# Two rounds of transposes through one PSUM bank, two banks for the attention outputs, and a deeper pipeline in a window attention

## What was changed

The transposed probabilities go through one bank in two rounds of four transposes, each copied by ScalarE on its own; the freed bank is a second one for the attended outputs, used in turn. `prob` has three buffers. The outputs are computed three steps behind the scores (two before), the projection and the residual add four (three before). The projection multiplies 98 columns at once, both images f, into one bank. The order of the work in a step is changed on every engine, and the plan of the norms moves some units to other slots.

```diff
--- before.py
+++ after.py
@@ -402,20 +402,20 @@
         sq = [sb(f"sq{i}", [P, 2, HALF]) for i in range(2)]
         lnv = [sb(f"lnv{i}", [P, 2, HALF]) for i in range(2)]
         rstd = [sb(f"rstd{i}", [P, 2, HALF]) for i in range(2)]
-        prob = [sb(f"prob{i}", [PAIR, 2, 2, QH * TOK]) for i in range(2)]
+        prob = [sb(f"prob{i}", [PAIR, 2, 2, QH * TOK]) for i in range(3)]
         mx = [sb(f"mx{i}", [PAIR, 2 * NH]) for i in range(2)]
         probT = [sb(f"probT{i}", [PAIR, NH, PAIR]) for i in range(2)]
         den, lden, rden = ([sb(f"{n}{i}", [P, 4 * TOK]) for i in range(2)] for n in ("den", "lden", "rden"))
         oT = [sb(f"oT{i}", [P, 4 * TOK]) for i in range(2)]
 
         ps_s = pb("ps_s", [P, 2, 512])
-        ps_t = pb("ps_t", [P, 2, 512])
+        ps_t = pb("ps_t", [P, 512])
         ps_n = pb("ps_n", [P, 2, 512])
         ps_v = pb("ps_v", [P, 512])
-        ps_o = pb("ps_o", [P, 512])
+        ps_o = pb("ps_o", [P, 2, 512])
         OUT = slice(0, 4 * TOK)
         DENOMINATORS = [16 + r % 16 for r in range(32)]
-        SCORES, PROJ = slice(0, 2 * QH * TOK), slice(2 * QH * TOK, 2 * QH * TOK + TOK)
+        SCORES, PROJ = slice(0, 2 * QH * TOK), slice(2 * QH * TOK, 2 * QH * TOK + PAIR)
         FIRST_HALF, SECOND_HALF = slice(0, HALF), slice(HALF, 2 * HALF)
 
         eps_set = sem("eps_set")
@@ -433,7 +433,7 @@
         def banks(u):
 
             idle = u.row == 0 if u.which == 1 else u.row == NW - 1
-            return ps_t if idle and u.half == 1 else ps_n
+            return ps_o if idle and u.half == 1 else ps_n
 
         def variant(s):
             if not b:
@@ -450,7 +450,7 @@
                 def scores(s):
                     pe.wait_ge(bd_ready, 2 * s + 2)
                     wait(pe, biased, s)
-                    wait(pe, x_ready, s - 3)
+                    wait(pe, x_ready, s - 4)
                     for f in range(2):
                         for h in range(2):
                             r = slice(C * h, C * h + C)
@@ -461,12 +461,10 @@
 
                 def project(s):
                     pe.wait_ge(o_ready, s + 1)
-                    pe.wait_ge(biased, min(s + 4, U))
+                    pe.wait_ge(biased, min(s + 5, U))
                     wait(pe, x_ready, s)
                     for i in range(2):
-                        for f in range(2):
-                            x = 2 * i + f
-                            last = nc.tensor.matmul(ps_s[C * i:C * i + C, f, PROJ], wt(b, "pT"), oT[s % 2][:, x * TOK:(x + 1) * TOK], start=True, stop=True)
+                        last = nc.tensor.matmul(ps_s[C * i:C * i + C, 0, PROJ], wt(b, "pT"), oT[s % 2][:, i * PAIR:(i + 1) * PAIR], start=True, stop=True)
                     last.then_inc(p_ps, 1)
 
                 def values(s):
@@ -478,25 +476,25 @@
                                                 fold.v[:], start=True, stop=True)
                     last.then_inc(v_ps, 1)
 
-                def transpose_probs(s):
+                def transpose_probs(s, h):
                     pe.wait_ge(exp_ready, s + 1)
-                    wait(pe, t_ready, s)
+                    wait(pe, t_ready, 2 * s + h)
+                    pairs = prob[s % 3][:].rearrange("p h f (j k) -> p (h f j) k", k=PAIR)
+                    for x in range(4):
+                        last = nc.tensor.transpose(ps_t[0:PAIR, x * PAIR:(x + 1) * PAIR], pairs[:, 4 * h + x, :], con("ident")[0:PAIR, 0:PAIR])
+                    last.then_inc(t_ps, 1)
+
+                def attend(s):
+                    pe.wait_ge(t_ready, 2 * s + 2)
+                    pe.wait_ge(v_ready, s + 1)
+                    wait(pe, o_ready, s - 1)
                     if s == 0:
                         pe.wait_ge(k_ready, 2)
-                    pairs = prob[s % 2][:].rearrange("p h f (j k) -> p (h f j) k", k=PAIR)
-                    for x in range(8):
-                        last = nc.tensor.transpose(ps_t[0:PAIR, x // 4, x % 4 * PAIR:(x % 4 + 1) * PAIR], pairs[:, x, :], con("ident")[0:PAIR, 0:PAIR])
-                    last.then_inc(t_ps, 1)
-
-                def attend(s):
-                    pe.wait_ge(t_ready, s + 1)
-                    pe.wait_ge(v_ready, s + 1)
-                    wait(pe, o_ready, s)
                     for x in range(4):
                         for h in range(2):
                             for j in range(2):
                                 at = 32 * (2 * h + j)
-                                last = nc.tensor.matmul(ps_o[at:at + 32, x * TOK:(x + 1) * TOK], v_bd[s % 2][:, 4 * x + 2 * h + j, :, :].rearrange("p z e -> p (z e)"),
+                                last = nc.tensor.matmul(ps_o[at:at + 32, s % 2, x * TOK:(x + 1) * TOK], v_bd[s % 2][:, 4 * x + 2 * h + j, :, :].rearrange("p z e -> p (z e)"),
                                                         probT[s % 2][:, 4 * h + 2 * (x % 2) + j, x // 2 * TOK:(x // 2 + 1) * TOK], start=True, stop=True)
                     last.then_inc(o_ps, 1)
 
@@ -505,7 +503,7 @@
                         wait(pe, xn_ready, u.n)
                         wait(pe, k_ready, u.made)
                     elif u.which == 2:
-                        pe.wait_ge(t_ready, U)
+                        pe.wait_ge(o_ready, U)
                     if u.which == 2:
                         pe.wait_ge(x_ready, NW * (u.row + 1))
                     for y, y0, ny in window_pieces(b, u.row):
@@ -554,16 +552,18 @@
                 for s in range(FIRST, LAST):
                     if live(s):
                         scores(s)
+                    if live(s - 3):
+                        attend(s - 3)
+                    if live(s - 2):
+                        transpose_probs(s - 2, 1)
+                    norms(s, 0)
                     if live(s - 1):
                         values(s - 1)
-                    if live(s - 2):
-                        attend(s - 2)
-                    norms(s, 0)
-                    if live(s - 3):
-                        project(s - 3)
+                    if live(s - 4):
+                        project(s - 4)
+                    norms(s, 1)
                     if live(s - 1):
-                        transpose_probs(s - 1)
-                    norms(s, 1)
+                        transpose_probs(s - 1, 0)
                     norms(s, 2)
 
             @block.scalar
@@ -573,13 +573,13 @@
 
                 def exponential(s):
                     act.wait_ge(shifted, s + 1)
-                    e = prob[s % 2][:].rearrange("p h f x -> p (h f x)")
+                    e = prob[s % 3][:].rearrange("p h f x -> p (h f x)")
                     nc.scalar.activation(e, e, ACT.Exp).then_inc(exp_ready, 1)
 
-                def copy_probs(s):
-                    act.wait_ge(t_ps, s + 1)
+                def copy_probs(s, h):
+                    act.wait_ge(t_ps, 2 * s + h + 1)
                     wait(act, o_ps, s - 1)
-                    nc.scalar.activation(probT[s % 2][:].rearrange("p (h x) q -> p h (x q)", h=2), ps_t[0:PAIR, :, 0:4 * PAIR], ACT.Copy).then_inc(t_ready, 1)
+                    nc.scalar.activation(probT[s % 2][:, 4 * h:4 * h + 4, :].rearrange("p x q -> p (x q)"), ps_t[0:PAIR, 0:4 * PAIR], ACT.Copy).then_inc(t_ready, 1)
 
                 def inverse_denominators(s):
                     act.wait_ge(shuffled, s + 1)
@@ -626,17 +626,19 @@
 
                 for s in range(FIRST, LAST):
                     behind(s - 1, 1)
+                    if live(s - 2):
+                        copy_probs(s - 2, 0)
                     roots(s - 1, 1)
                     behind(s - 1, 2)
-                    roots(s - 1, 2)
                     if live(s - 1):
                         exponential(s - 1)
+                    roots(s - 1, 2)
+                    if live(s - 2):
+                        copy_probs(s - 2, 1)
                     behind(s, 0)
-                    if live(s - 2):
-                        inverse_denominators(s - 2)
+                    if live(s - 3):
+                        inverse_denominators(s - 3)
                     roots(s, 0)
-                    if live(s - 1):
-                        copy_probs(s - 1)
 
             @block.vector
             def _(dve):
@@ -648,23 +650,23 @@
                 def spread_denominators(s):
                     dve.wait_ge(o_ps, s + 1)
                     wait(dve, lden_ready, s - 1)
-                    nc.vector.stream_shuffle(den[s % 2][:], ps_o[:, OUT], DENOMINATORS).then_inc(shuffled, 1)
+                    nc.vector.stream_shuffle(den[s % 2][:], ps_o[:, s % 2, OUT], DENOMINATORS).then_inc(shuffled, 1)
 
                 def normalize_heads(s):
                     wait(dve, p_ps, s - 1)
                     dve.wait_ge(den_ready, s + 1)
-                    nc.vector.tensor_tensor(oT[s % 2][:], ps_o[:, OUT], rden[s % 2][:], ALU.mult).then_inc(o_ready, 1)
+                    nc.vector.tensor_tensor(oT[s % 2][:], ps_o[:, s % 2, OUT], rden[s % 2][:], ALU.mult).then_inc(o_ready, 1)
 
```

(28 more changed lines are left out.)

## The program it belongs to

```python
h = _layernorm(x, n1g, n1b).reshape(B, 56, 56, 64)
if shift > 0: h = jnp.roll(h, (-shift, -shift), axis=(1, 2))
xw = window_partition(h)                       # windows of 7 x 7 = 49 tokens
q, k, v = split_heads(xw @ qkv_w.T + qkv_b)    # 8 heads of 8
attn = einsum('bhnd,bhmd->bhnm', q * SCALE, k) + rpb   # + mask where shifted
attn = softmax(attn, axis=-1)
o = einsum('bhnm,bhmd->bhnd', attn, v).reshape(B_, 49, 64) @ proj_w.T + proj_b
x = x + roll_back(window_reverse(o))
y = _layernorm(x, n2g, n2b)
x = x + gelu(y @ w1.T + b1) @ w2.T + b2
```

## Where the time went without the edit

| what | us |
|---|---|
| time, median of 3 runs (lowest, highest) | 942.14 (937.36, 942.64) |
| the profiled execution's own time, its span | 942.19, 940.4 |
| busy: TensorE, ScalarE, VectorE, GpSimd | 830.3, 677.5, 638.7, 507.6 |
| TensorE's weight loads | 497.2 |
| transposes of the probabilities, 1024 matmuls | 113.3 |
| copies of them, 128 | 104.2 |
| projection, 1024 matmuls | 57.6 |

### Profiler output for the unedited kernel

How to read it: one execution, slowest core, us unless ns; L and a number is a source line. 1 busy time by engine, 2 the same in 40 slices (tenths; PEclk the granted TensorE clock), 3 DMA queues, 4 the chain that set the end, 5 groups by cost and what they waited for, 6 DMA issues and landing times. The chain is left out here.

```text
span 940.4 us, 27969 instructions
## 1 busy us (share of the span) xinstructions
PE 830.3 (88%) x11050; PEld 497.2 (53%) x11050; DVE 638.7 (68%) x1415; ACT 677.5 (72%) x1335; POOL 507.6 (54%) x580
## 2 busy tenths in 40 slices
PE   6789999999998897999999999988986687757996
PEld 2257777777766333677777777663332243323342
DVE  3558888888887112688888888871216999688448
ACT  4567888888887665578888888776655655654667
POOL 4078887788775001788877887754703467200000
PEclk9999999999999798799999999997998898877999
DMA  3000000000000000000000000001000000000003
GB/s 102 1 2 3 3 3 2 3 3 3 3 2 3 1 1 1 2 3 3 3 3 3 3 3 3 2 3 55 1 1 0 0 1 0 0 0 1 1 20 118
DMA packets 4072, 8.67 MB, mean 9 GB/s; under 512 B 834, under 2 KB 3112, under 8 KB 3944
## 3 DMA queue, kind: packets, MB, share of 16 engines
q1 hardware_dynamic: 3944, 6.90, 2.2%
HBM read 3.68 MB, written 3.21 MB: 7 GB/s over the span
## 5 line engine op out<-in xcount | busy, mean ns | idle before, releaser
L755 POOL TENSOR_TENSOR at_prob<-at_prob,at_mx 98x784 f32<-98x784 f32 x128 | 192.4, 1503 | 96.6 <-DVE at_mx L667 95.3
L662 DVE TENSOR_TENSOR at_prob<-at_ps_s,table 98x784 f32<-98x784 f32 x128 | 124.1, 970 | 37.3 <-PE at_ps_s L457 37.2
L457 PE MATMUL at_ps_s<-k_bd,q_bd 64*98 64x196 f32 x1024 | 119.9, 353 | 7.7 <-DVE X L702 4.2
L667 DVE TENSOR_REDUCE at_mx<-at_prob 98x16 f32<-98x784 f32 x128 | 122.5, 957 | 0.1
L577 ACT ACTIVATE at_prob<-at_prob 98x784 f32<-98x784 f32 x128 | 109.1, 852 | 17.9 <-POOL at_prob L755 17.8
L488 PE MATMUL at_ps_t<-common,at_prob 98*98 98x98 f32 x1024 | 113.3, 254 | 6.8 <-ACT at_prob L577 6.8
L582 ACT ACTIVATE at_probT<-at_ps_t 98x784 f32<-98x784 f32 x128 | 104.2, 814 | 7.1 <-PE at_ps_t L488 5.7
L733 POOL TENSOR_TENSOR k_bd<-at_k_sb,common 128x392 f32<-128x392 f32 x128 | 109.2, 853 | 0.0
L488 PEld LDWEIGHTS at_ps_t<-common,at_prob 98*98 98x98 f32 x1024 | 87.6, 128 | 16.3 <-ACT at_prob L577 9.7
L457 PEld LDWEIGHTS at_ps_s<-k_bd,q_bd 64*98 64x98 f32 x1024 | 77.6, 165 | 33.4 <-issue 18.0
L739 POOL TENSOR_SCALAR X<-X,folded_pb 128x392 f32<-128x392 f32 (+2 forms) x34 | 41.1, 1209 | 91.6 <-PE at_ps_t L523 91.6
(11 more groups left out here) (210 smaller groups left out, 1526.4 us busy)
## 6 DMA issues: line engine op xcount, KB each, us to landing
out<-res SPq DMA_DIRECT2D x14, 224.0 KB, 2.0
block_w<-in_blocks SPq DMA_DIRECT2D x2, 485.5 KB, 4.2
pat<-in_patches SPq DMA_DIRECT2D x12, 56.0 KB, 2.8
ew<-in_ew SPq DMA_DIRECT2D x1, 512.0 KB, 4.1
tail_w<-in_tail_w SPq DMA_DIRECT2D x1, 475.5 KB, 3.3
table<-in_biases SPq DMA_DIRECT2D x2, 150.1 KB
ew<-in_ew SPq DMA_DIRECT2D x1, 256.0 KB, 4.2
common<-in_common SPq DMA_DIRECT2D x1, 204.0 KB, 2.9
```

The lines of the kernel that those rows point to most:

```text
L457: last = nc.tensor.matmul(ps_s[0:PAIR, h, f * QH * TOK:(f + 1) * QH * TOK], q_bd[s % 2][r, f, :, :].rearrange("p i q -> p (i q)"), k_bd[s ...
L662: nc.vector.tensor_tensor(prob[s % 2][:], ps_s[0:PAIR, :, SCORES].rearrange("p h (f x) -> p h f x", f=2), own, ALU.add).then_inc(biased, 1)
L667: nc.vector.reduce_max(mx[s % 2][:], prob[s % 2][:].rearrange("p h f (j k) -> p (h f j) k", k=TOK), AX.X).then_inc(max_ready, 1)
L755: nc.gpsimd.tensor_tensor(scored, scored, mx[s % 2][:].unsqueeze(2).to_broadcast([PAIR, 2 * NH, TOK]), ALU.subtract).then_inc(shifted, 1)
```

## Measured

Faster: a run takes 0.91% less time than it did.

| | median us | ratio to before, 95% interval |
|---|---|---|
| before (6 runs, 937.36 to 942.64) | 940.64 | 1 |
| after (6 runs, 930.01 to 933.64) | 931.72 | 0.9909 [0.9883, 0.9934] |

The change takes 8.9 us off.

A forecast was written before the change was run, and what follows sets the result against it. The prediction took TensorE to bound the attention stages: 942 us, less 10 for the projection and 3 for idle time, plus 2 at the block ends, gave 931 us, 80% range 914 to 947 us.

The forecast's parts named there:

- within 1%: Outcome case for the whole kernel: time within 1% of before, chance 0.31.
- faster by over 1%: Outcome case for the whole kernel: time more than 1% below before, chance 0.50.
- TensorE sets the pace: Attention stages: TensorE busy 39.55 of 40 us, so its issued work counts and added buffers remove little waiting.
- The projection: 0.08 us per step, 10 us: Projection on TensorE: four instructions of 98 columns take 0.29 us instead of 0.37, saving 10 us over 128 steps.
- The transposes keep their 0.81 us: Transposes of the probabilities on TensorE: number unchanged, so their 0.81 us stays.
- Half of TensorE's idle time back, 3 us: Attention stages: half of the 0.45 us in 40 that TensorE idles, over some 480 us, saves 3 us.
- About 1 us more at the end of each block: Ends of the two blocks: the longer pipeline costs about 1 us each.
- ScalarE's second copy off the path: ScalarE: two evictions of 0.58 us for one of 0.81 add 0.35 us per step, still below TensorE's 3.8.
- The strongest way to slower: Between projection and next scores: TensorE waits 0.2 us each step for the residual add, ending at 955 us; slower, chance 0.19.

## Looking back

### Why the prediction hit, though half of its steps failed

The time, 931.72 us, is the forecast of 931 us to a microsecond, and much of that is luck. The kernel before ran at 940.64 us beside it and not at 942, so the gain was 8.9 us where 11 were forecast; at 0.9% it falls into the case "within 1%", to which the forecast gave 0.31, and not into "faster by over 1%", to which it gave 0.50. And its first step, that TensorE alone sets the pace, is wrong. The main cause of the gain is the new order of TensorE's work, which the prediction did not price at all: the attended outputs right behind the scores, and the values later. With the values alone put first again and all else of the change kept, the kernel took 954.78 us, 23 us more than after and 15 us more than before. With the values first the rest of the change is a loss; the order turns it into a gain of 8.9 us.

- *TensorE sets the pace, the only wait ahead of the scores is 2.0 us in 240, so what counts is what TensorE has to issue.* This is the step that failed. A loop over VectorE (bias, shuffle of the denominators, maxima, residual add, next scores) took 3.62 us before, as long as TensorE's own work in a step that has a variance and no other norm work. The listed wait of 2.0 us holds only gaps in the records of matmuls, whose ends are modelled. Another wait in the same loop was not looked for: between bias and maxima the shuffle waited for the outputs, which TensorE issued behind the values. The Trainium skill, Perfetto Trace Analysis, section Identifying the Most-Contended Engine, says that the busy share of matmuls is no good measure of how close a kernel is to TensorE's limit and names MFU (the work done as a share of the engine's peak) and the busy share of weight loads instead. The traces agree on the matmuls: from before to after they went from 39.55 to 39.82 us busy in 40 while the steps became shorter. The weight loads went from 28.63 to 27.64; whether they are the better measure is not shown here.
- *The projection: 0.08 us per step, 10 us.* The size on TensorE was right (0.417 to 0.339 us per step, 0.056 of the difference without any wait), what it is worth was not. The projection of 98 columns alone in the kernel before took 941.29 us against 942.18, no gain: in some steps the scores waited for the residual add instead, in others TensorE's norm work waited for ScalarE. In the changed kernel, where the loop takes 3.39 us, putting the old projection back cost 5.1 us by the medians.
- *The transposes keep their 0.81 us.* Wrong by 0.106 us per step: two rounds of four took 0.942 us against 0.836 us for eight. Four transposes (98*98 in the rows) took 0.38 us up to the values (128*98), but 0.47 us up to the norms (64*64) and, in the kernel with the values first, also up to the projection (128*64); the values took 0.53 us right behind transposes and 0.61 us behind other work. In most steps both rounds now end at work of another shape, where before one did. The Trainium skill, TensorEngine Tiling (Array Packing), section Key Properties, says that changing the tiling mode drains TensorE, and these numbers agree with it. With one round and one output bank in the new order the kernel took 929.47 us: the second round, with its second copy and second output bank, costs a little, 2 to 4 us, and no wait was seen that the second bank would remove.
- *Half of TensorE's idle time back, 3 us.* Not shown as such. What stands in its place is the shorter loop: steps without norm work went from 3.62 to 3.39 us. The last seven steps of the two blocks gave 2.3 us, the first eight 2.2 and some 1.5 us (an estimate without the longer half clock in the execution of before, from the 29.64 us that these steps of the second block took with the projection alone), the 96 steps between 2.2 us.
- *About 1 us more at the end of each block.* Right in direction, half the size: 0.4 and 0.6 us.
- *ScalarE's second copy off the path.* Not on the path as far as the traces show: the copies rose from 104.2 to 125.4 us busy, +0.17 us per step instead of the 0.35 feared, and ScalarE was busy for 35.79 of 40 us.
- *The strongest way to slower, a wait of 0.2 us ahead of the scores in each step.* It came, but small. The listed wait was 2.0 us in 240 before and 1.7 after, but in four of the eight steps of a row of windows (0, 1, 4 and 6, counted from 0) the scores of after start 0.146 us behind the end of the residual add, and the four transposes ahead of them took 0.61 us in step 0 and 0.52 us in the other three, against 0.47 us where norm work followed. That is about 0.035 us per step, an estimate from these differences. In the other steps norm work stands between the projection and the scores.

So the errors cancelled: a projection overvalued, a second round not priced, and a reorder not priced. That the deeper pipeline is what permits the order is argued, not tried: no run had the new order at the old depth. In before, the copy of the probabilities ends 0.59 us after the place where the outputs would then start (158.36 against 157.77 us, from a copy that starts at 157.55 and takes 0.81 us, and scores that start at 156.93 and take 0.84 us), so they would wait about that long, an estimate. What was tried at the old depth is the other way to shorten the loop: with the shuffle moved behind the maxima it fell to 3.52 us, but the reciprocal of the denominators and the copy behind it came later, the outputs waited for the copy (9.5 us in 240 instead of 3.8), and the kernel took 947.08 us.

Where the 23 us of the order lie is read from the two traces, and the parts were not tried alone. Of the 1.65 us per eight steps in the middle of a block, 0.96 are in the two steps where the values stood behind work that ScalarE must finish with: from queries and keys to the next centring it was 2.18 us in five kernels with three different amounts of transposes and projection between, and 2.24 us in after, where the values fill the time. Another 0.69 are in the three steps where the second round stood right ahead of the values; some 0.5 of these are the change of shape named above, an estimate from 0.17 us in the one that shows no wait. The loop over VectorE, 3.62 against 3.39 us, shows in the few steps without norm work. So the order's worth holds for this plan of the norms and these two rounds; with one round the same move cost 17.9 us.

Open: why the kernel with one round and the values first (947.34 us, new depth) is 6 us slower than the one with the projection alone (941.29 us, old depth) was not tried. The traces put it at two steps of each row in which the norm work stands elsewhere on TensorE, 0.46 and 0.25 us, and not at the depth itself.

### What to carry to other kernels

Before pricing a saving on the busiest engine, follow the loop from one step to the next through the other engines and compare its length with the step: where both are equal, as here at 3.62 us, shortening either alone need not give anything. In an in-order software pipeline, put first what another engine's chain waits for in its middle, and use work that nobody waits for as cover behind work that another engine must evict. Price a split by the extra entry and exit of each piece, not by the number of its instructions.

### What the runs showed of the hardware that was not expected

Around the start of the second block TensorE's clock is at its lower level (1.2 of 2.4 GHz). In before the granted clock was 1.00 up to 366 us and 0.50 from 368 us; TensorE had been busy for 0.38 us from 364 to 366 and 0.84 us from 366 to 368 us. How long the clock stays there differs between executions. The granted clock of 375 to 390 us (the number behind the five busy times), before, projection alone and after:

```profile
375.00:390.00 15.00, 13.30 (x140) 8.75 (x134) 7.33 (x11) 6.60 (x13) 10.07 (x12) 0.55 0.00 1
```

```profile
375.00:390.00 15.00, 12.04 (x196) 8.19 (x191) 8.83 (x15) 8.91 (x17) 12.30 (x15) 0.82 0.01 1
```

```profile
375.00:390.00 15.00, 13.38 (x222) 9.65 (x220) 11.66 (x22) 11.91 (x26) 12.96 (x15) 0.96 0.01 3
```

From these means the lower level lasts until about 388, 380 and 376 us, an estimate, which is 12, 4 and 4 us into the block (its first scores start at 376.6, 376.7 and 372.6 us). The first eight steps of that block took 32.18 us in the first of these and 29.64 us in the second, two kernels with nearly equal medians (942.18 and 941.29 us). The runs of before spread from 937.36 to 944.02 us, and a pair of single profiles can therefore differ by more or less than the kernels do.
